# A four-phase graph network on one core: source lookups put ahead of all dense blocks of layer 0, scores computed beside chunks 0 and 1

### What is the reference?

```python
deg = segment_sum(ones, col); dinv = where(deg > 0, deg ** -0.5, 0)
norm = dinv[row] * dinv[col]
h = x
for l in range(5):
    edge_fea = concatenate([edge_attr[:, 3:] @ ew1[l], edge_attr[:, 0:3] @ ew2[l]], axis=-1)
    agg = segment_sum(norm[:, None] * (h[row] + edge_fea), col)
    h = relu(concatenate([h, agg], axis=1) @ mlp_w[l] + mlp_b[l])
    h = (h - h.mean(0)) * rsqrt(h.var(0) + 1e-5) * bn_g[l] + bn_b[l]
    if l != 4: h = relu(h)
```

### What does the change do?

The lookups of all pieces run with nothing else of TensorE between them. Then every chunk, 0 to 6, goes through one loop, with the slot products of the next chunk between its blocks and its score rows waited for ahead of its last block. VectorE's and ScalarE's programs and the DMA queue's program are put in the matching order. The one-hot of the high part of a source is laid out with the 25 blocks innermost. The first-part weights of layer 1 are loaded and split ahead of layer 0's last outputs instead of behind them.

```diff
-        oh_hi = [cut(adj32, 20896 + 400 * i, 400, f16).rearrange("p (h b e) -> p h b e", h=2, b=NB) for i in range(2)]
+        oh_hi = [cut(adj32, 20896 + 400 * i, 400, f16).rearrange("p (e b) -> p e b", b=NB) for i in range(2)]
+        iot25 = cut(adj32, 22320, 16, f16)
...
+            V.tensor_copy(iot25, iot[:, 0:32])
...
@@ DMA queue
-                for q in range(3, CH):
-                    es_out(q)
+                es_out(3)
+                es_in_slot(3)
                 for q in range(2, CH):
-                    if q > 2:
-                        es_in_slot(q)
+                    if q == CH - 1:
+                        sp.wait_ge(es_hi, CH)
+                        sp.wait_ge(es_lo, CH)
+                        load_w(2, 1, 0)
+                        load_w(3, 1, 1)
                     keep(q)
+                    if q == 2:
+                        es_out(4)
+                        es_out(5)
+                        es_out(6)
+                    if 2 < q < CH - 1:
+                        es_in_slot(q + 1)
...
-            load_w(2, 1, 0)
-            load_w(3, 1, 1)
@@ ScalarE
-                for k in range(NBAT):
-                    keep_windows(2, k)
-                act.wait_ge(win_kept, 3 * KEEPS)
-                for c in range(2):
-                    es_high(c, c, S_ES / S_TAB)
...
+                es_high(0, 0, S_ES / S_TAB)
+                for q in range(2, CH):
                     slot_free(q)
+                    if q == 3:
+                        act.wait_ge(dnv_stored, 48)
                     for k in range(NBAT):
                         keep_windows(q, k)
+                        if k == 0:
+                            lin_out(0, q - 2)
+                        if q == 2 and k == 3:
+                            es_high(1, 1, S_ES / S_TAB)
                     act.wait_ge(win_kept, (q + 1) * KEEPS)
                     es_high(q, q, S_ES / S_TAB)
-                    lin_out(0, q - 1)
+                lin_out(0, CH - 2)
+                w_high(2, 1, 0)
+                w_high(3, 1, 1)
                 lin_out(0, CH - 1)
@@ VectorE
-                    step(V.tensor_tensor(oh_hi[j % 2], shi_h[:, j * PIECE:(j + 1) * PIECE].rearrange("p (h e) -> p h e", h=2).unsqueeze(2)
-                                         .broadcast_to((P, 2, NB, HALF)), iot_rep[:, 0:NB, :].unsqueeze(1).broadcast_to((P, 2, NB, HALF)),
-                                         ALU.is_equal))
+                    step(V.tensor_tensor(oh_hi[j % 2], shi_h[:, j * PIECE:(j + 1) * PIECE].unsqueeze(2).broadcast_to((P, PIECE, NB)),
+                                         iot25[:, 0:NB].unsqueeze(1).broadcast_to((P, PIECE, NB)), ALU.is_equal))
...
-                                             oh_hi[j % 2][:, h, :, :].rearrange("p b e -> p e b"), ALU.mult))
+                                             oh_hi[j % 2][:, h * HALF:(h + 1) * HALF, :], ALU.mult))
...
                 for j in range(PIECES):
-                    if j % 2 == 0:
-                        ring(1, j // 2)
                     if j + 1 < PIECES:
                         onehots(j + 1)
                     last = lookup(j)
...
-                ring(2, 0)
-                ring(2, 1)
-                ring(2, 2)
+                ring(1, 0)
+                ring(1, 1)
+                ring(1, 2)
+                ring(1, 3)
                 es_mask(0)
-                ring(2, 3)
-                ring(2, 4)
+                ring(1, 4)
+                ring(1, 5)
                 es_sum(0)
                 es_mask(1)
-                ring(2, 5)
+                ring(1, 6)
+                ring(2, 0)
+                es_low(0)
+                ring(2, 1)
+                dve.wait_ge(bc_in, 16)
+                scale_out(0)
+                ring(2, 2)
+                chunk_stats(0, 0)
                 es_sum(1)
                 es_mask(2)
+                ring(2, 3)
+                es_low(1)
...
+                for c in range(2, CH):
                     scale_out(c)
+                    if c + 2 < CH:
+                        ring(c + 2, 2)
                     chunk_stats(0, c)
+                    if c + 2 < CH:
+                        for k in range(3, NBAT):
+                            ring(c + 2, k)
+                    if c + 3 < CH:
+                        ring(c + 3, 0)
+                        ring(c + 3, 1)
+                    if c + 2 < CH:
+                        es_low(c + 2)
+                    if c == CH - 2:
+                        w_low(2, 1, 0)
+                        w_low(3, 1, 1)
@@ TensorE
                 for n in range(2 * PIECES):
                     select(n)
-                    windows(1, groups(n, 2 * PIECES))
-                    if n < NB - 1:
-                        block(0, n, parts)
-                pe.wait_ge(win_kept, 2 * KEEPS)
-                for b in range(NB - 1):
-                    block(1, b, parts)
-                    windows(2, groups(b, NB - 1))
-                es_rows(0)
-                block(0, NB - 1, parts, last_block=True)
                 pe.wait_ge(w_lo, 2)
                 pe.wait_ge(sel_used, 2 * PIECES)
-                lin_product(0)
-                es_rows(1)
-                block(1, NB - 1, parts, last_block=True)
...
-                for g in range(3, CH):
+                for g in range(CH):
                     acc_free(g)
                     pe.wait_ge(win_kept, (g + 1) * KEEPS)
                     for b in range(NB):
```

More of the change, by code:

```diff
@@ L617, in _ @@
                 keep(1)
-                for q in range(3, CH):
-                    es_out(q)
+                es_out(3)
+                es_in_slot(3)
                 for q in range(2, CH):
-                    if q > 2:
-                        es_in_slot(q)
-                    keep(q)
+                    if q == CH - 1:
+                        sp.wait_ge(es_hi, CH)
+                        sp.wait_ge(es_lo, CH)
+                        load_w(2, 1, 0)
+                        load_w(3, 1, 1)
+                    keep(q)
+                    if q == 2:
[4 more added lines that the diff above has]
+                        es_in_slot(q + 1)
                     if q >= SLOTS:
@@ L809, in _ @@
                     keep_windows(1, k)
-                for k in range(NBAT):
-                    keep_windows(2, k)
-                act.wait_ge(win_kept, 3 * KEEPS)
-                for c in range(2):
-                    es_high(c, c, S_ES / S_TAB)
[L815 to L826, removed]
+                es_high(0, 0, S_ES / S_TAB)
+                for q in range(2, CH):
                     slot_free(q)
+                    if q == 3:
+                        act.wait_ge(dnv_stored, 48)
                     for k in range(NBAT):
                         keep_windows(q, k)
+                        if k == 0:
+                            lin_out(0, q - 2)
+                        if q == 2 and k == 3:
+                            es_high(1, 1, S_ES / S_TAB)
                     act.wait_ge(win_kept, (q + 1) * KEEPS)
                     es_high(q, q, S_ES / S_TAB)
-                    lin_out(0, q - 1)
+                lin_out(0, CH - 2)
+                w_high(2, 1, 0)
+                w_high(3, 1, 1)
                 lin_out(0, CH - 1)
-            w_high(2, 1, 0)
-            w_high(3, 1, 1)
             for l in range(LAYERS):
@@ L1279, in _ @@
+                es_low(0)
[4 more added lines that the diff above has]
+                chunk_stats(0, 0)
                 es_sum(1)
                 es_mask(2)
+                ring(2, 3)
+                es_low(1)
+                ring(2, 4)
+                es_sum(2)
+                es_mask(3)
+                ring(2, 5)
                 ring(2, 6)
                 ring(3, 0)
-                es_sum(2)
-                es_mask(3)
@@ L1285, in _ @@
-                es_low(0)
-                dve.wait_ge(bc_in, 16)
-                es_low(1)
                 ring(3, 1)
-                scale_out(0)
-                chunk_stats(0, 0)
+                es_low(2)
                 scale_out(1)
+                ring(3, 2)
                 chunk_stats(0, 1)
[L1293 to L1297, removed]
+                es_sum(3)
@@ L1298, in _ @@
+                es_mask(4)
+                ring(3, 3)
+                ring(3, 4)
+                es_sum(4)
+                es_mask(5)
+                ring(3, 5)
                 ring(3, 6)
-                es_low(2)
-                es_low(3)
+                es_sum(5)
+                es_mask(6)
                 ring(4, 0)
                 ring(4, 1)
[L1303 to L1309, removed]
+                es_low(3)
@@ L1310, in _ @@
+                es_sum(6)
+                for c in range(2, CH):
+                    scale_out(c)
                     if c + 2 < CH:
-                        ring(c + 2, 0)
-                        ring(c + 2, 1)
-                    scale_out(c)
+                        ring(c + 2, 2)
                     chunk_stats(0, c)
```

(6 more changed lines are left out.)

### What does the profiler show before the change?

One profiled execution on the slowest core, in us unless ns is written; L12 is line 12 of the kernel. 1 busy time (PEld: TensorE's weight loads), 2 busy tenths in 40 slices (PEclk: granted clock), 3 DMA queues, 4 the chain that ended last, 5 costly groups with the idle time before them and its releaser, 6 DMA issues.

```text
span 1825.9 us, 23591 instructions
## 1 busy us (share of the span) xinstructions
PE 1636.8 (90%) x10003; PEld 958.5 (52%) x10003; DVE 831.6 (46%) x1649; ACT 413.1 (23%) x874; POOL 114.1 (6%) x116
## 2 busy tenths in 40 slices
PE   4797866889799959998999899969999999999997
PEld 3676533556455535555555555435555555555554
DVE  7875664552667673116211611274343223334332
ACT  2511222342510041004100500082222111222111
POOL 1000255000000000000000000000000221000000
PEclk8855777899899989999999999989999999999999
DMA  6532232355224433431433144565544333376610
GB/s 167 213 133 100 105 116 77 106 189 177 69 69 132 147 105 116 149 126 64 138 126 126 64 155 126 127 139 127 138 153 149 127 126 126 127 139 141 156 56 22
DMA packets 351336, 225.99 MB, mean 124 GB/s; under 512 B 174898, under 2 KB 347597, under 8 KB 349430
## 3 DMA queue, kind: packets, MB, share of 16 engines
q1 hardware_dynamic: 350214, 221.98, 40.4%
q0 software_dynamic: 1008, 2.41, 0.5%
HBM read 150.08 MB, written 34.16 MB: 101 GB/s over the span
## 4 chain that ended last, share of the span: by engine, by line
PE 78%; DVE 11%; ACT 3%; DMA 3%; issue 3%; POOL 2%; SPq 0%; DVEq 0%; POOLq 0%; ACTq 0%
PE ps L1511 62%; PE ps L1495 5%; PE ps L1528 4%; PE ps L1815 4%; PE ps L1658 3%; POOL adj L396 2%; DMA adj<-slo_row 2%; DVE adj L1198 1%; PE ps L1671 1%; DVE adj L1199 1%; DVE adj L985 1%; DVE dop L978 1%; ACT adj L866 1%; DVE adj L1216 1%; DVE adj L936 1%
## 5 line engine op out<-in xcount | busy, mean ns | idle before, releaser
L1511 PE MATMUL ps<-adj,work 128*128 128x448 f16 x4900 | 1003.4, 361 | 18.1 <-DVE adj L936 12.3
L1511 PEld LDWEIGHTS ps<-adj,work 128*128 128x128 f16 x4900 | 485.3, 100 | 447.5 <-issue 36.1
L1511 PE MATMUL ps<-adj 128*128 128x448 f16 x1400 | 267.5, 352 | 0.0
L985 DVE TENSOR_TENSOR adj<-ps,adj 128x448 f32<-128x448 f32 x70 | 43.4, 620 | 376.9 <-PE ps L1511 376.9
L1511 PEld LDWEIGHTS ps<-adj 128*128 128x128 f16 x1400 | 136.8, 98 | 126.0 <-issue 0.4
L719 ACT ACTIVATE adj<-adj,fcol 128x448 f32<-128x448 f32 x70 | 46.6, 668 | 543.1 <-DVE adj L988 543.1
L936 DVE SCALAR_TENSOR_TENSOR work<-ps,work 128x448 f16<-128x448 f32 (+3 forms) x75 | 43.1, 614 | 244.8 <-ACT work L911 241.1
L1658 PE MATMUL ps<-adj 128*128 128x100 f16 x784 | 101.1, 276 | 57.3 <-DVE adj L1199 48.1
L782 ACT ACTIVATE adj<-ps 128x400 f16<-128x400 f32 x196 | 93.6, 502 | 221.3 <-PE ps L1658 221.3
L1495 PE MATMUL ps<-adj,work 128*128 128x256 f16 (+1 forms) x750 | 99.6, 288 | 38.0 <-DVE work L974 38.0
L1658 PEld LDWEIGHTS ps<-adj 128*128 128x128 f16 x784 | 83.7, 150 | 84.6 <-DVE adj L1199 53.5
(11 more groups left out here) (159 smaller groups left out, 1036.5 us busy)
## 6 DMA issues: line engine op xcount, KB each, us to landing
adj<-adj_dram SPq DMA_DIRECT2D x42, 2800.0 KB, 10.4
adj_dram<-adj SPq DMA_DIRECT2D x7, 2800.0 KB, 10.1
adj<-slo_row SPq DMA_DIRECT2D x13, 1024.0 KB, 4.7
att_table<-adj SPq DMA_DIRECT2D x2, 3328.0 KB, 14.4
adj<-in_x SPq DMA_DIRECT2D x8, 640.0 KB, 9.0
adj<-in_L_gnn_mlp_w SPq DMA_DIRECT2D x10, 256.0 KB, 9.4
key_table<-adj SPq DMA_DIRECT2D x1, 1664.0 KB
dnv_table<-adj SPq DMA_DIRECT2D x1, 1664.0 KB
```

The source lines that it names most:

```text
L985: V.tensor_tensor(raw[:, h, at], acc[g % 2][h], bc[:, at], ALU.mult).then_inc(acc_read, 1)
L1511: last = T.matmul(acc[g % 2][h], part[:, a, b, h * P:(h + 1) * P], slot(g)[:, b, :], start=(b == 0 and a == 0), stop=ends)
```

### What were the times without the change?

| what | value |
|---|---|
| median of three runs | 1828.28 us (1827.11 to 1828.80) |
| profiled execution, its own time | 1827.78 us |
| its span in the profile | 1825.9 us, mean granted clock 0.924 |
| TensorE matmuls busy | 1636.8 us, 90% |
| VectorE busy | 831.6 us, 46% |
| ScalarE busy | 413.1 us, 23% |
| GpSimd busy | 114.1 us, 6% |

### What happened to the run time?

The edit saved 2.7% of the run time.

The changed kernel takes 1778.74 us (median of 4 runs, 1777.16 to 1782.24) where the kernel before took 1828.35 us in the same session (4 runs). The ratio is 0.9729, with a 95% interval of 0.9717 to 0.9742. That is 49.6 us less.

A forecast was written before the change was run, and what follows sets the result against it. Layer 0 was taken as held back by half-clock lookups and the score chain. Ending it at 425 instead of 458 us saves 33 us, early weights 5: 1828 - 38 = 1790 us, range 1773 to 1812.

The forecast's parts named there:

- the term for the chunks: Layer 0 behind the lookups: 240 us for all seven chunks plus 14 us for score waits and a slow clock.
- The lookups: Layer 0's 13 pieces of lookups, two buffers: 6 us a piece, 78 us, some 83 with the start, ending at 171 us.
- the 5 us of start: Start of layer 0's lookups: lifts the 78 us for 13 pieces to some 83 us.
- the selections: Lookup matmuls on TensorE, left alone by the change: 4.2 us for a piece, at half clock.
- the broadcast: Load each lookup piece needs before its comparison: estimated at 5 us.
- 1 us for VectorE's product: VectorE's product in each lookup piece, before TensorE may go on: at most 0.9 us, entered as 1 us.
- The 37.4 us as the pace of a chunk: Layer 0 behind the lookups: six chunks at 37.4 us each, the pace of a later chunk in the kernel before.
- The last step: Last chunk of layer 0, without slot products: about 17 us behind its linear product, after six chunks at 37.4 us.
- the 14 us: Added to layer 0's chunks: first chunk's score chain, a second short wait for chunk 1's scores, a slow clock at the start.
- the 40 us of idle go: TensorE behind the lookups: the score chain now runs beside chunks 0 and 1, so 40 us of idle disappear.
- The weights: Border to layer 1: its weights, whose second half was fetched at 462.7 us, are there early, 5 us less.
- The other side: Lookups stay broadcast-bound at 8.7 us a piece, score waits return: layer 0 ends near 465 us, total 1833 us; slower 0.04.

### Why was the prediction right in direction, and 12 us short?

The forecast was 1790 us, 38 us less; measured were 1778.74 us, 49.6 less. The order of events was as forecast. The direction and most of the size are earned, but that the term for the chunks came within 7 us (254 against 247.6) is partly luck: it left out one stretch and counted another too long.

**The lookups.** Forecast was 6 us a piece, 78 us for 13 pieces and 83 with the start, ending at 171 us. The pace was that (12.0 us for two pieces), but the pace already holds the start: they ran from 89 to 165 us. The mis-sized term is the 5 us of start, which with rounding made 6 us. Of the terms of a turn, the selections (forecast 4.2, measured 4.1 us) and the broadcast (5 and 4.9) were right. The forecast's 1 us for VectorE's product and 0.5 us without a name stand in the trace as the second comparison of 1.0 us, which it did not name, and 0.8 us with the product of 0.57 in it; there only the sum is right. That the new one-hot layout counts for nothing was right: with the old layout put back the kernel took 1778.33 us.

**The chunks behind the lookups.** Forecast were 240 us (six steps of 37.4 us from one linear product to the next, and 17 us behind the last) and 14 us more for waiting scores and a slow clock, 254 in all; measured were 247.6 (165.3 to 412.9 us). Four things differ:

- The 37.4 us as the pace of a chunk in the new loop is the step that failed. In that pace the kernel before had a wait at each border between chunks, where VectorE wrote the score rows ahead of the next comparisons and ScalarE its outputs ahead of the next copies. The change turns both orders round, and chunks 3 and 4 took 33.9 and 32.1 us, 8.8 us less than forecast. For the step between chunks 4 and 5, 37.4 us before, these are 3.8 us of idle time and 1.5 us of busy time, as the granted clock is 1.00 instead of 0.95. With the two old orders alone put back, the kernel took 1790.23 us, 11.5 us more, 10.5 of them between the linear products of chunks 3 and 6.
- The last step is 29.2 us in both kernels, 8.2 less than forecast.
- The 11.2 us from the end of the lookups to chunk 0's linear product are not in the sum.
- Chunks 0, 1 and 2 take 38.3, 41.0 and 45.5 us, 12.6 us more than three of 37.4. The reason was not foreseen: instructions of VectorE are held while GpSimd's product runs.

So the 14 us stand against 23.8 us of these last two, and the last step's 8.2 us cover most of the difference.

**The score chain.** That "the 40 us of idle go" was half right: TensorE is still idle for 24 of the 141 us from 165 to 306 us (before: 42 of 123, from 202 to 325). Nor does the chain run beside chunks 0 and 1 only: its products run from 183 to 294 us, beside chunks 0 to 2 and into chunk 3. TensorE's wait of 12.3 us for chunk 0's score rows became 2.2, and VectorE's waits of 14.9 us for the score rows' transfers are gone. Its waits of 27.5 us for GpSimd went only in name. In the kernel before, five of the seven products made VectorE wait and two held an instruction of it, 10 us beyond its usual time; now each of the seven holds one, for 4.0 to 5.4 us, 34 us in all. What GpSimd costs VectorE is nearly the same, 37.5 and 34 us. With the product cut from 128 to 8 elements a row, the kernel before gained 34.4 us (1794.62) and the changed one 28.8 us (1749.91).

**The weights.** Forecast 5 us. The way from the last block of layer 0 to the first product of layer 1 fell from 13.9 to 8.8 us. With the weights alone late it was 5.0 us longer in the trace, and the median rose by 2.9 us, which is not clear of the noise.

**The main cause, and what is only a difference.** Up to the linear product of chunk 3 the changed kernel is 36.5 us ahead (337.75 to 301.22). The lookups alone first, without the rest, bring 6.7 of them (the kernel took 1821.12 us, 7.9 less than before): 16 us of TensorE's busy time go, because dense blocks no longer run at the 0.50 clock of the lookup stretch, and 9.6 us of idle time come. So the strongest part is not the swap that names the change. It is the new order behind it, 29.8 us (331.07 to 301.22): the score steps spread out with comparisons between them, no last block held back until the next chunk is through, and a chunk's score rows fetched before all later ones are stored. The stretch from the lookups' end to that linear product, first with the lookups alone moved, then in the changed kernel (length, busy us of PE, PEld, DVE, ACT, POOL, clock, DMA share, GB/s):

```profile
165.20:331.07 165.87, 119.11 (x725) 75.42 (x726) 94.96 (x109) 49.70 (x100) 62.74 (x19) 0.82 0.28 90
165.20:301.22 136.02, 111.77 (x726) 73.81 (x726) 119.64 (x109) 48.97 (x100) 67.66 (x19) 0.91 0.29 91
```

TensorE does the same work in both. Of the 29.8 us, 22.5 are idle time and 7.3 busy time, at a clock of 0.91 instead of 0.82. VectorE runs the same 109 instructions and is busy for 24.7 us more; five more instructions held beside a product make 24.3 of them. So the score chain did not become cheaper for VectorE. TensorE waits less for it: its waits for comparisons fell from 34.5 to 14.3 us and those for score rows from 12.3 to 2.2, while one of 6.9 us for ScalarE's copies is new. The gain does not need the full product: with it cut to 8 elements a row in both kernels the change still brings 44.7 of its 49.6 us (1794.62 to 1749.91).

These 29.8 us are the difference of two traces; no kernel had this part alone, and what each of its three orders is worth is not shown. With 8.8 us at the chunk borders and 5.1 at the weights the sum is 50.4 us, as the spans differ (1825.9 and 1775.5).

**The other side.** The way to a slower kernel was lookups at 8.7 us a piece. It did not come: 76 us for 13 pieces are 5.8 us each. Its time of 1833 us does not follow from its own end of layer 0: 465 us instead of 458 gives 1835 us, or 1830 with the weights early.

### What carries over to other kernels?

Ask of a stage's measured pace what it is made of before you carry it into a new order: 5.3 of the 37.4 us a chunk were waits, and the lower clock that came with them, that the same diff took away. A list of waits does not show an instruction that is held while it counts as busy: compare the same instructions' busy time before and after. A wait in the middle of an in-order engine's program delays everything behind it, so put the work that TensorE needs next ahead of steps that wait for a transfer or another engine. Taking a small, latency-bound stage out of a dense one gave only 8 us here, since it swaps slow busy time for idle time; what paid was to fill the waits of the next stage.

### What did the runs show of the hardware?

**VectorE is held by GpSimd's product.** In the changed kernel, by the timeline:

```profile
271.91 7.40 POOL L397 TENSOR_TENSOR adj<-adj 112x2048 f32<-112x2048 f32 x1 [2.34 <-DVE adj L1234]
275.16 5.24 DVE L1204 TENSOR_TENSOR adj<-adj 128x2048 f16<-128x2048 f16 x1 [1.35 <-PE ps L1676]
...
284.43 9.46 POOL L397 TENSOR_TENSOR adj<-adj 112x2048 f32<-112x2048 f32 x1 [5.12 <-DVE adj L1234]
...
288.40 5.74 DVE L1246 TENSOR_SCALAR adj<-adj 4x448 f16<-4x448 f32 x1
```

In the kernel before, where L936 otherwise takes 0.62 us and ends TensorE's wait of 12.31 us:

```profile
249.15 5.66 POOL L396 TENSOR_TENSOR adj<-adj 112x2048 f32<-112x2048 f32 x1 [0.80 <-DVE adj L1229]
249.46 5.83 DVE L936 SCALAR_TENSOR_TENSOR adj<-adj 4x448 f16<-4x448 f32 x1
```

In the changed kernel a comparison of 1.22 us takes 5.24 us and ends 1.09 us after the product (280.40 and 279.31 us). A scaling of four rows, elsewhere 0.39 us, takes 5.74 us and ends 0.25 us after the other product. The product is longer too where comparisons run around its start: 9.46 us here, against 5.65 at its shortest. The last of these holds is behind the longest wait of TensorE in this stretch, 6.94 us up to 300.64 us: VectorE reaches chunk 2's outputs only at 297 us, and ScalarE's copies stand behind them. With the product cut to 8 elements a row no such comparison between 165 and 306 us took over 1.23 us. The Trainium skill, "SBUF — State Buffer", section "Who interferes with whom", has VectorE and GpSimd share one port pair under an exclusive lock, taken by VectorE instructions with two inputs in SBUF against a GpSimd instruction that reads, and by some others; by that rule the later one is blocked until the first is through, and the trace agrees, to 1.09 us.

**The innermost step sets VectorE's time in both directions.** With the 25 blocks innermost, the product of 400 fp32 elements takes 570 ns instead of 915 (the one-hots read in sequence instead of every sixteenth), while the comparison of 800 fp16 elements takes 985 ns instead of 568 (one input repeated innermost instead of the outer way). With the old layout put back in the changed kernel they are 959 and 568 ns. The Trainium skill, "VectorE: DVE Perf Modes", section "Mode 2×_1P — pack two bf16 into one 32-bit read", asks for 16-bit data with step ±1 on such an instruction; the second pair of numbers agrees.

**The lookup stretch stays at the lower clock.** Lookups by themselves had a granted clock of 0.51 (53 of 77 us busy), as the mixed stretch of before had 0.50 with 98 of 114 us busy; right behind them, with blocks and slot products, it was 0.89 (30 of 31 us busy, 165 to 196 us of the kernel with the lookups first).
